# A bank for each PSUM use, full-shape transposes of the probabilities, and gathers with waits of their own

## The chip, the cores and the metric

The kernel runs on all 8 cores of one Trainium2 chip, each with its eighth of the batch; the cores exchange nothing. The metric is device time in microseconds, of the slowest core. TensorE (PE) multiplies, VectorE (DVE) and ScalarE (ACT) work elementwise and reduce, GpSimd (POOL) multiplies elementwise and issues the gathers of table rows, SyncE (SP) only issues DMAs.

## The reference, cut to what matters

A recommender: 2048 samples, each of 39 tokens (13 numbers and 26 categories) of 64 features, three attention layers of two heads, then one logit for each sample.

```python
num_emb = num_features[:, :, None] * W_num[None] + b_num[None]
cat_emb = cat_tables[jnp.arange(NUM_CAT), cat_features]      # 26 tables of 1250 rows
x = jnp.concatenate([num_emb, cat_emb], axis=1)              # (2048, 39, 64) float32
for l in range(3):
    Q, K, V = (x @ wq.T), (x @ wk.T), (x @ wv.T)             # two heads of 32
    attn = softmax(einsum('bqhd,bkhd->bhqk', Q, K) / sqrt(32))
    x = einsum('bhqk,bkhd->bqhd', attn, V) @ wo.T + x @ wres.T
y = sigmoid(x.reshape(2048, -1) @ W_final.T + b_final)
```

## The kernel before, in words

Each core has 256 samples. Three samples side by side (`J`) are a row of 117 tokens (`TOK`), two such rows lie on the two halves of the 128 partitions (`T`, 64 features each), and two groups of that kind (`G`) form a chunk of 12 samples. There are 43 groups and so 22 chunks, the last with one group (`groups_in`, `rows_in`).

For each chunk and layer, TensorE makes the keys, with W_Q folded in (`project_keys`, L391, bank `ps_key`), the scores (`score`, L437, two banks `ps_s`), the values with W_O folded in (`project_values`, L402, two banks `ps_val`), the skip product x·W_Res (`skip_into`, L447) and, adding onto it, attention times values (`mix_values`, L456). Ahead of the mix the probabilities must be turned, with samples' keys on the partitions: `turn_probs` (L425) multiplies blocks of 39 rows by the identity, 16 products for each chunk and layer. `ps_ty` is a tile of two banks; the skip and mix results (`ps_y`) have the first 234 columns of its second bank, and the turned probabilities have columns from 234 on in both. A float32 matmul shows as two instructions in the trace, a transpose as one. The last layer has no values: `project_worth` (L413) gives each key token its part of the logit, and POOL multiplies it by the exponentials (`multiply_worth`, L307).

VectorE takes the maxima (L746), subtracts them (L753), sums the exponentials (L727), inverts (L733) and scales (`probabilities`, L739). For the last layer it sums POOL's product (`head_logits`, L767), multiplies by the inverse (`head_means`, L774) and adds the two heads (`add_heads`, L779). ScalarE copies everything from PSUM to SBUF (L631), takes the exponentials (L679) and copies the turned probabilities three times, each with the mask of one sample (`spread`, L670). POOL also multiplies numbers by their weights and adds the bias (L278, L288), multiplies the skip part (`multiply_skip`, L297), and gathers: `gather_main` (L247) takes two thirds of a chunk's category tokens, `gather_rest` (L255) the remaining third of two chunks at once. `turn` (L378 to L383) transposes the gathered tokens, with full array shape.

Each engine runs its instructions in the order written. The loop over `STEPS` is a pipeline by hand: in one step layer 0 works on chunk `this`, layer 1 on the chunk before it, layer 2 on the one before that, and `worth` on a still older one. Every engine has its own order of these parts. Semaphores for each layer (`s_done`, `p_ready`, ...) count chunks; the variables `keys_taken`, `turned_taken` and so on tell TensorE when a bank is free. `turn_probs` waits for `r_done`, the end of its own `skip_into`, as both write `ps_ty`. POOL issues up to three gathers a step, the first and third behind a wait on `val_done[0]` and `s_done[2]`. Ahead of the loop the index arithmetic runs on VectorE and TensorE, and the products of the weights are made.

Of the kernel before, what the change touches and what calls it, by code (L numbers as in the profile page):

```python
# [18 lines left out]
P = 128  # L19
# [5 lines left out]
J = 3  # L25
# [4 lines left out]
QROWS = HALF + F  # L30
GROUP = T * J
# [19 lines left out]
AHEAD, PAST = 3, 4  # L51
STEPS = range(-AHEAD, CHUNKS + PAST)


# [5 lines left out]
def rows_in(c):  # L60

    return HALF * (groups_in(c) - 1) + F


def recsys_attention(nc, num, cat, tables, w_key, w_val, wres_t, w_fin, b_fin, out):
    with ExitStack() as ctx:
# [51 lines left out]
        x = [sb(f"x{n}", [P, 2, G, TOK]) for n in range(L)]  # L118
        keys = [sb(f"keys{n}", [P, G, J, H, F]) for n in range(L)]
        vals = [sb(f"vals{n}", [TOK, T, G, H, E]) for n in range(L - 1)]  # L120
        probs = [[sb(f"probs{n}", [QROWS, T, H, J, F])] for n in range(L - 1)]
        probs.append([sb(f"probs{L - 1}_{k}", [QROWS, T, H, J, F]) for k in range(2)])
        top = [sb(f"top{n}", [QROWS, T, H, J]) for n in range(L)]
        den = [sb(f"den{n}", [QROWS, T, H, J]) for n in range(L)]
        inv = [sb(f"inv{n}", [QROWS, T, H, J]) for n in range(L)]
        mix = [sb(f"mix{n}", [TOK, T * H, J, G, F]) for n in range(L - 1)]

        worth = sb("worth", [QROWS, T, H, J, F])
        gain = sb("gain", [QROWS, T, H, J, F])
        skip = sb("skip", [P, G, J, F])  # L130
        num_h = sb("num_h", [QROWS, T, H, J])
        part_h = sb("part_h", [QROWS, T, H, J])
        partial = sb("partial", [QROWS, T, CHUNKS, J])
# [3 lines left out]
        ps_key, ps_x = bank("ps_key"), bank("ps_x")  # L137


        ps_ty = ctx.enter_context(nc.psum_tensor("ps_ty", [P, G, 512], F32))  # L140
        ps_y = ps_ty[:, 1, :]
# [43 lines left out]
        inv_ready = each_layer("inv_ready")  # L185
# [9 lines left out]
        part_done = sem("part_done")  # L195
        fin_done = sem("fin_done")
# [6 lines left out]
        TURNED = G * TOK + G * TOK % 2  # L203
# [3 lines left out]

        def chunks_at(i):

            return [i - lag if 0 <= i - lag < CHUNKS else None for lag in range(-AHEAD, PAST + 1)]  # L210

        def tokens_of(n, c):

            return x[n][:, c % 2, 0:groups_in(c)].rearrange("p g x -> p (g x)")

        def probs_of(n, c):

            return probs[n][c % len(probs[n])]
# [5 lines left out]
        with nc.Block() as block:  # L224
# [17 lines left out]
            def _(pool):  # L242
# [17 lines left out]
                def gather_next(i, k):  # L260

                    m, odd = (i + 3) // 2, (i + 3) % 2
                    if 1 <= m < PAIRS:
                        if odd == 0:
                            if k < 2:
                                gather_main(2 * m, k)
                            else:
                                gather_rest(m, 0)
                        elif k == 0:
                            gather_rest(m, 1)  # L270
                        else:
                            gather_main(2 * m + 1, k - 1)
# [18 lines left out]
                def multiply_skip(c):  # L291

                    pool.wait_ge(x_ready[last_l], c + 1)
                    if c:
                        pool.wait_ge(skip_summed, c)
                    ng = groups_in(c)
                    nc.gpsimd.tensor_tensor(skip[:, 0:ng].rearrange("p g j f -> p (g j) f"),  # L297
                                            x[last_l][:, c % 2, 0:ng].rearrange("p g (j f) -> p (g j) f", j=J),
                                            skip_w[:].unsqueeze(1).to_broadcast([P, ng * J, F]), ALU.mult).then_inc(skip_ready, 1)

                def multiply_worth(c):
                    pool.wait_ge(val_ready[last_l], c + 1)
                    pool.wait_ge(exp_ready[last_l], c + 1)
                    if c:
                        pool.wait_ge(num_done, c)
                    rows = rows_in(c)
                    nc.gpsimd.tensor_tensor(gain[0:rows].rearrange("p t h j k -> p (t h j k)"),  # L307
                                            probs_of(last_l, c)[0:rows].rearrange("p t h j k -> p (t h j k)"),
                                            worth[0:rows].rearrange("p t h j k -> p (t h j k)"), ALU.mult).then_inc(gain_ready, 1)
# [29 lines left out]
                for t in range(T):  # L339
                    gather_main(1, t)  # L340

                for i in STEPS:
                    ahead3, ahead2, ahead1, this, past1, past2, past3, past4 = chunks_at(i)

                    if this is not None:
                        pool.wait_ge(val_done[0], this + 1)
                    gather_next(i, 0)
                    if ahead2:
                        multiply_numbers(ahead2)
                        add_bias(ahead2)  # L350
                    gather_next(i, 1)
                    if past2 is not None:
                        multiply_skip(past2)
                    if past3 is not None:
                        multiply_worth(past3)
# [577 lines left out]
```

## Time and profile before

| | us |
|---|---|
| median of three runs | 271.3 |
| lowest and highest | 269.31, 273.31 |
| span of the profiled execution, slowest core | 267.4 |
| span, fastest core | 261.4 |

The profiled execution has no time of its own on record beside its span; the median of the runs is 3.9 us above the span. The span goes from the first to the last instruction of a core. In the rows further down, PE are TensorE's matmuls and PEld its weight loads, a shape such as 64*64 is the part of the array that is used (rows * columns), `out<-in` names the tiles, and what stands in brackets behind an instruction is the idle time before it and what ended it.

### The profile page before, as it was taken

The numbers are of one execution on the slowest core, as the hardware profiler recorded it, in microseconds if no ns is written. First come the engines' busy times: TensorE is split into PE (matmuls) and PEld (weight loads), VectorE is DVE, ScalarE is ACT, GpSimd is POOL, SyncE is SP. The second block draws the span as 40 slices with busy tenths as digits, with TensorE's granted clock in tenths as the row PEclk, the third lists the DMA queues.
The fourth block names the chain that finished last, engine by engine and source line by source line (L and its number), as shares of the span: only waits on it lengthen the run. The fifth ranks groups of instructions, "written<-read, shape, count | busy, mean of one in ns | idle before, by whom it ended". The sixth has DMA issues, their size and how long they took to land.

```text
span 267.4 us, 12443 instructions; the slowest of 8 cores (261.4 to 267.4 us)
## 1 busy us (share of the span) xinstructions
PE 231.8 (87%) x5457; PEld 182.4 (68%) x5457; DVE 210.8 (79%) x432; ACT 176.3 (66%) x398; POOL 134.9 (50%) x166
## 2 busy tenths in 40 slices
PE   5785879999999999999999999999999999877431
PEld 5653657787777777777777777778778678656321
DVE  3513456799999999999999999999999988893561
ACT  0024348878778778878868878877877877864320
POOL 4775416459448458458458457467467232022030
PEclk9999999999999999999999999999999999997655
DMA  3010000000000000000000000000000000000000
GB/s 73 16 22 12 4 12 13 13 13 10 10 13 10 10 10 13 12 12 13 10 10 13 10 10 14 10 10 15 11 10 13 6 2 5 2 2 2 0 5 0
DMA packets 3100, 3.06 MB, mean 11 GB/s; under 512 B 1918, under 2 KB 2060, under 8 KB 3046
## 3 DMA queue, kind: packets, MB, share of 16 engines
q0 software_dynamic: 2112, 1.77, 3.6%
q8 instruction: 44, 0.72, 1.2%
q1 hardware_dynamic: 686, 0.28, 0.7%
q10 hardware_dynamic: 248, 0.20, 0.3%
q14 instruction: 10, 0.08, 0.1%
HBM read 2.24 MB, written 0.00 MB: 8 GB/s over the span
## 4 chain that ended last, share of the span: by engine, by line
PE 50%; DVE 37%; ACT 4%; issue 4%; DMA 2%; POOL 0%; DVEq 0%; ACTq 0%
PE ps_ty L456 11%; PE ps_s L437 10%; PE ps_key L391 10%; DVE probs L753 8%; DVE partial L779 8%; DVE top L746 8%; PE ps_ty L425 7%; PE ps_val L402 5%; DVE probs L739 4%; DVE den L727 4%; ACT mix L670 3%; DVE inv L733 2%; PE ps_ty L447 2%; PE ps_x L378 2%; DVE partial_skip L761 1%
## 5 line engine op out<-in xcount | busy, mean ns | idle before, releaser
L670 ACT ACTIVATE mix<-ps_ty,same 117x312 f32<-117x312 f32 (+1 forms) x132 | 58.5, 516 | 26.8 <-PE ps_ty L425 26.8
L247 POOL DMA_INDIRECT tok_main<-in_tables,row_main x44 | 52.4, 1191 | 43.5 <-PE ps_val L402 33.8
L391 PE MATMUL ps_key<-x,key_w 64*64 64x234 f32 (+1 forms) x528 | 67.8, 368 | 0.9 <-ACT x L631 0.9
L746 DVE TENSOR_REDUCE top<-ps_s 103x12 f32<-103x468 f32 (+1 forms) x66 | 42.1, 638 | 20.9 <-PE ps_s L437 19.1
L631 ACT ACTIVATE keys<-ps_key 128x468 f32<-128x468 f32 (+1 forms) x66 | 37.4, 567 | 26.9 <-PE ps_key L391 26.9
L727 DVE TENSOR_REDUCE den<-probs 103x12 f32<-103x468 f32 (+1 forms) x66 | 41.8, 633 | 12.9 <-ACT probs L679 9.2
L456 PE MATMUL ps_ty<-mix,vals 117*64 117x117 f32 x688 | 45.8, 274 | 4.8 <-ACT mix L670 4.5
L425 PEld LDWEIGHTS ps_ty<-ident,probs 39*64 39x64 f32 (+1 forms) x1376 | 31.4, 132 | 23.0 <-issue 22.2
L391 PEld LDWEIGHTS ps_key<-x,key_w 64*64 64x64 f32 x528 | 42.6, 139 | 6.3 <-issue 1.4
L456 PEld LDWEIGHTS ps_ty<-mix,vals 117*64 117x64 f32 x688 | 36.1, 138 | 15.6 <-issue 14.5
L425 PE MATMUL ps_ty<-ident,probs 39*64 39x39 f32 (+1 forms) x1376 | 35.4, 224 | 12.8 <-DVE probs L739 10.8
L437 PE MATMUL ps_s<-keys,x 64*39 64x78 f32 x1548 | 43.0, 236 | 2.4 <-issue 2.3
L753 DVE TENSOR_TENSOR probs<-ps_s,top 103x468 f32<-103x468 f32 (+1 forms) x66 | 42.6, 645 | 2.3
L679 ACT ACTIVATE probs<-probs 103x468 f32<-103x468 f32 (+1 forms) x66 | 39.1, 593 | 5.4 <-DVE probs L753 5.3
L255 POOL DMA_INDIRECT tok_rest<-in_tables,row_rest x22 | 22.0, 998 | 37.4 <-PE ps_val L402 34.4
L437 PEld LDWEIGHTS ps_s<-keys,x 64*39 64x39 f32 x1548 | 32.0, 115 | 10.9 <-issue 8.1
L402 PE MATMUL ps_val<-val_w,x 64*53 64x128 f32 (+1 forms) x688 | 33.2, 284 | 0.3 <-issue 0.3
L297 POOL TENSOR_TENSOR skip<-x,skip_w 128x234 f32<-128x234 f32 (+1 forms) x22 | 14.6, 663 | 33.7 <-ACT x L631 33.2
L739 DVE TENSOR_TENSOR probs<-probs,inv 103x468 f32<-103x468 f32 (+1 forms) x44 | 28.4, 645 | 1.5
L307 POOL TENSOR_TENSOR gain<-probs,worth 103x468 f32<-103x468 f32 (+1 forms) x22 | 25.9, 1180 | 3.2 <-ACT probs L679 3.2
L447 PE MATMUL ps_ty<-x,res_w 64*64 64x234 f32 (+1 forms) x176 | 27.2, 367 | 0.0
L631 ACT ACTIVATE vals<-ps_val 117x512 f32<-117x512 f32 (+1 forms) x44 | 25.9, 588 | 0.0
(86 smaller groups left out, 233.7 us busy)
## 6 DMA issues: line engine op xcount, KB each, us to landing
tok_main<-in_tables,row_main POOLq DMA_INDIRECT x44
tok_rest<-in_tables,row_rest POOLq DMA_INDIRECT x22
key_in<-in_w_key ACTq DMA_DIRECT2D x1, 144.0 KB, 2.8
val_in<-in_w_val SPq DMA_DIRECT2D x1, 144.0 KB, 4.0
res_w<-in_wres_t SPq DMA_DIRECT2D x2, 32.0 KB
num_in<-in_num ACTq DMA_DIRECT2D x1, 52.4 KB
fin_in<-in_w_fin SPq DMA_DIRECT2D x1, 41.8 KB
cat_sb<-in_cat SPq DMA_DIRECT2D x1, 27.1 KB
```

Source lines behind the costliest of these rows:

```text
L247: pool.indirect_dma_start(out=tok_main[:, c, t, :], out_offset=None, in_=tab_rows, in_offset=bass.IndirectOffsetOnAxis(ap=row_main[:, c, t ...
L391: last = nc.tensor.matmul(ps_key[half, h * G * TOK:h * G * TOK + groups_in(c) * TOK], key_w[half, n, h, :], tokens_of(n, c)[half], start=T ...
L402: last = nc.tensor.matmul(ps_val[first:end, t, g * H * E:(g + 1) * H * E], x[n][half, c % 2, g, first:end], val_w[half, n, :, :].rearrange ...
L425: last = nc.tensor.matmul(ps_ty[first:end, g, k:k + F], probs[n][0][rows, t, h, :, :].rearrange("p j k -> p (j k)")[:, first:end], ident[r ...
L437: last = nc.tensor.matmul(to[:, :, j, :], x[n][half, c % 2, g, j * F:(j + 1) * F], keys[n][half, g, j, :, :], start=True, stop=True, skip_ ...
L456: last = nc.tensor.matmul(ps_y[E * t:E * (t + 1), g * TOK:(g + 1) * TOK], vals[n][:, t, g, h, :], mix[n][:, t * H + h, :, g, :], start=Fal ...
L631: return nc.scalar.activation(to, of, ACT.Copy)
L670: last = nc.scalar.activation(mix[n][:, :, j, 0:groups_in(c), :].rearrange("p n g q -> p g n q"), ps_ty[0:TOK, 0:groups_in(c), TURNED:TURN ...
L679: nc.scalar.activation(probs_of(n, c)[0:rows], probs_of(n, c)[0:rows], ACT.Exp, scale=SCALE).then_inc(exp_ready[n], 1)
L727: nc.vector.tensor_reduce(den[n][0:rows].rearrange("p t h j -> p (t h j)"), probs_of(n, c)[0:rows].rearrange("p t h j k -> p (t h j) k"), ...
L746: nc.vector.tensor_reduce(top[n][0:rows].rearrange("p t h j -> p t (h j)"), ps_s[0:rows, :, 0:J * H * F].rearrange("p t (r k) -> p t r k", ...
L753: nc.vector.tensor_tensor(probs_of(n, c)[0:rows].rearrange("p t h j k -> p t (h j) k"), ps_s[0:rows, :, 0:J * H * F].rearrange("p t (r k) ...
```

## The change

- The turned probabilities have a bank of their own (`ps_t`), the skip and mix results another (`ps_y`). `turn_probs` becomes one transpose for each half and head, of all 104 rows (`TURN_ROWS`) with the identity: four for each chunk and layer. Row 103 of `probs`, which no softmax writes, is zeroed once. The wait for `r_done` moves from `turn_probs` to `mix_values`.
- The layers swap the partition halves (`half_of`): the skip product of a layer goes from one half to the other. It is written between the keys of head 0 and of head 1 (`project`).
- Buffers `x`, `keys`, `vals`, `probs`, `mix`, `worth`, `gain` and `skip` have two or four copies each.
- `head_means` and `add_heads` are taken out of the loop. Sums go to `num_all` and `den_all`; one reciprocal and one multiplication over 20 chunks run in the step after the 20th, another pair for the last two chunks at the end, and TensorE adds the heads.
- All chunks, the last too, are computed with two groups.
- POOL's loop has a new order; each gather in it has its own wait, and two gathers of a chunk that stood side by side are apart, though two gathers of neighbouring chunks can still follow each other.
- The order of the parts in the loops of TensorE, ScalarE and VectorE is new, and the oldest part (`worth`) lies one step further back on POOL.
- In the start the exponential's table is loaded by a one-column activation, the index copy for the rest gathers stands ahead of the clearing of `ps_s` and most other memsets, the products of the output weights go to `ps_y` and stand before the first token transposes.

```diff
-                            k = TURNED + (t * H + h) * F
-                            for g in range(groups_in(c)):
-                                rows = slice(HALF * g, HALF * g + F)
-                                for first, end in TILES:
-                                    last = nc.tensor.matmul(ps_ty[first:end, g, k:k + F],
-                                                            probs[n][0][rows, t, h, :, :].rearrange("p j k -> p (j k)")[:, first:end],
-                                                            ident[rows, rows], start=(g == 0), stop=True, skip_group_check=True)
+                            k = (t * H + h) * P
+                            last = nc.tensor.transpose(ps_t[0:TOK, k:k + TURN_ROWS],
+                                                       probs[n][:, c % 2, t, h, :, :].rearrange("p j k -> p (j k)"),
+                                                       ident[0:TURN_ROWS, 0:TURN_ROWS])
...
+        def half_of(n, t):
+            side = (t + n) % 2
+            return slice(E * side, E * (side + 1))
...
+                def project(i, keys=None, skip=None):
+                    for c in at(i, keys[1]) if keys else []:
+                        keys_of_head(keys[0], c, 0)
+                    for c in at(i, skip[1]) if skip else []:
+                        skip_into(skip[0], c)
+                    for c in at(i, keys[1]) if keys else []:
+                        keys_of_head(keys[0], c, 1)
```

The new order of TensorE (`at(i, lag)` is chunk `i - lag`, if there is one):

```diff
+                for i in range(CHUNKS + 4):
+                    for c in at(i, 1):
+                        score(0, c)
+                    project(i, keys=(1, 2), skip=(1, 3))
+                    for c in at(i, 4):
+                        project_worth(c)
+                    for c in at(i, 3):
+                        mix_values(1, c)
+                    for c in at(i, 2):
+                        score(1, c)
+                    for c in at(i, 0):
+                        turn_tokens(c)
+                    for c in at(i, 1):
+                        project_values(0, c)
+                    project(i, keys=(2, 3))
+                    for c in at(i, 1):
+                        turn_probs(0, c)
+                    for c in at(i, 2):
+                        project_values(1, c)
+                    project(i, keys=(0, 0), skip=(0, 1))
+                    for c in at(i, 3):
+                        score(2, c)
+                    for c in at(i, 1):
+                        mix_values(0, c)
+                    for c in at(i, 2):
+                        turn_probs(1, c)
```

ScalarE's new order in a step: `exponentials(0)`, `take_worth`, `take_y(1)`, `take_x`, `take_values(0)`, `take_keys(2)`, `exponentials(1)`, `spread(0)`, `take_keys(0)`, `take_values(1)`, `exponentials(2)`, `take_y(0)`, `spread(1)`, `take_keys(1)`. VectorE's: `maxima(0)`, `subtract(0)`, `sums(0)`, `invert(0)`, `maxima(1)`, `probabilities(0)`, `subtract(1)`, `skip_logits`, `head_logits`, `sums(1)`, `invert(1)`, `probabilities(1)`, `maxima(2)`, `subtract(2)`, `sums(2)`. POOL's loop:

```diff
+                for i in range(CHUNKS + 9):
+                    for c in at(i, 4):
+                        if c > 1:
+                            add_bias(c)
+                    for c in at(i, 9):
+                        multiply_worth(c)
+                    for c in at(i, 8):
+                        multiply_skip(c)
+                    for k in at(i, 1):
+                        if k >= 5:
+                            pool.wait_ge(key_done[1], k - 4)
+                        gather_next(k, 2)
+                    for k in at(i, 0):
+                        if k >= 7:
+                            pool.wait_ge(key_done[2], k - 6)
+                        gather_next(k, 1)
+                    for c in at(i, 3):
+                        if c > 1:
+                            multiply_numbers(c)
+                    for k in at(i, 2):
+                        if k >= 4:
+                            pool.wait_ge(den_ready[1], k - 3)
+                        gather_next(k, 0)
```

## Rows read from the trace of the kernel before

**Rows 1.** The page's line of busy time, share and instructions by engine.
```profile
...
PE 231.8 (87%) x5457; PEld 182.4 (68%) x5457; DVE 210.8 (79%) x432; ACT 176.3 (66%) x398; POOL 134.9 (50%) x166
...
```

**Rows 2.** Busy time of each engine in three steps, with clock and DMA.
```profile
...
39.43:49.13 9.70, 9.52 (x250) 7.57 (x251) 7.08 (x14) 7.75 (x18) 4.99 (x6) 1.00 0.07 13
...
149.79:159.90 10.11, 9.73 (x252) 7.69 (x252) 9.49 (x19) 8.02 (x18) 6.12 (x7) 1.00 0.06 11
220.47:230.16 9.69, 9.26 (x238) 7.49 (x239) 8.52 (x19) 7.61 (x19) 1.90 (x2) 1.00 0.01 3
...
```

**Rows 3.** The chain of waits in order: start us, us, what.
```profile
...
154.05 0.66 DVE top L746
...
155.38 1.31 DVE partial L779
...
158.30 0.56 DVE den L727
...
159.15 0.66 DVE probs L739
...
```

**Rows 4.** POOL's instructions in time: start us, us, engine, line, operation.
```profile
...
155.47 1.18 POOL L307 TENSOR_TENSOR gain<-probs,worth 103x468 f32<-103x468 f32 x1
...
```

**Rows 5.** Groups by line, 130 to 200 us: count, busy us, mean ns, idle before.
```profile
...
L670 ACT ACTIVATE mix<-ps_ty,same 117x312 f32<-117x312 f32 x42 | 18.8, 522 | 6.6 <-PE ps_ty L425 6.6
...
L779 DVE TENSOR_TENSOR partial<-part_h 103x6 f32<-103x6 f32 x7 | 9.8, 1404 | 0.0
...
```

**Rows 6.** TensorE's products in time, from 155.6 to 161.9 us.
```profile
...
155.64 0.61 PE L437 MATMUL ps_s<-keys,x 64*39 64x78 f32 x24
156.05 0.99 PE L391 MATMUL ps_key<-x,key_w 64*64 64x234 f32 x8
156.97 1.02 PE L456 MATMUL ps_ty<-mix,vals 117*64 117x117 f32 x16
157.93 0.61 PE L413 MATMUL ps_val<-x,out_w 64*39 64x117 f32 x16
158.45 0.61 PE L437 MATMUL ps_s<-keys,x 64*39 64x78 f32 x23
...
159.90 0.62 PE L425 MATMUL ps_ty<-ident,probs 39*64 39x39 f32 x31 [0.38 <-DVE probs L739]
160.32 0.30 PE L402 MATMUL ps_val<-val_w,x 64*53 64x128 f32 x2
...
160.79 0.98 PE L391 MATMUL ps_key<-x,key_w 64*64 64x234 f32 x8
...
```

**Rows 7.** TensorE's products in time, from 151.5 to 154.4 us.
```profile
...
151.60 0.31 PE L378 MATMUL ps_x<-ident,tok_main 104*128 104x104 f32 x1
151.74 0.25 PE L380 MATMUL ps_x<-ident,tok_rest 104*128 104x104 f32 x1
151.83 0.23 PE L383 MATMUL ps_x<-ident,tok_num 78*128 78x78 f32 x1
152.00 1.02 PE L456 MATMUL ps_ty<-mix,vals 117*64 117x117 f32 x16
...
153.53 0.61 PE L447 MATMUL ps_ty<-x,res_w 64*64 64x234 f32 x4
153.95 0.75 PE L391 MATMUL ps_key<-x,key_w 64*64 64x234 f32 x5
154.35 0.25 PE L425 MATMUL ps_ty<-ident,probs 39*53 39x39 f32 x2
...
```

**Rows 8.** All engines' instructions in time, in the start.
```profile
...
13.15 1.28 ACT L631 ACT_TABLE_LOAD   x1 [13.15 <-PE ps_x L383]
...
14.96 1.83 PE L391 MATMUL ps_key<-x,key_w 64*64 64x234 f32 x8 [0.46 <-ACT x L631]
...
20.07 0.65 DVE L753 TENSOR_TENSOR probs<-ps_s,top 103x468 f32<-103x468 f32 x1
...
21.37 0.64 DVE L727 TENSOR_REDUCE den<-probs 103x12 f32<-103x468 f32 x1 [0.66 <-ACT probs L679]
...
```

More of the change, by code:

```diff
@@ L125, in recsys_attention @@
[L125 to L133, printed above, removed]
+        x = [sb(f"x{n}", [P, 4, G, TOK]) for n in range(L)]
+        keys = [sb(f"keys{n}", [P, 2, G, J, H, F]) for n in range(L)]
@@ L340, in _ @@
                     gather_main(1, t)
[L342 to L355, printed above, removed]
-                    if past2 is not None:
-                        pool.wait_ge(s_done[2], past2 + 1)
-                    gather_next(i, 2)
+                multiply_numbers(1)
+                add_bias(1)
+                for i in range(CHUNKS + 9):
[21 more added lines that the diff above has]
+                        gather_next(k, 0)
                 for k in range(4):
@@ new lines, in skip_into @@
+                def skip_into(n, c):
+                    pe.wait_ge(x_ready[n], c + 1)
+                    if c == 0:
+                        pe.wait_ge(res_loaded, 16 * T)
+                    wait(*held["y"])
+                    for t in range(T):
+                        half = half_of(n, t)
+                        last = nc.tensor.matmul(ps_y[half_of(n + 1, t), 0:G * TOK], res_w[half, n, :], tokens_of(n, c)[half],
+                                                start=True, stop=False, skip_group_check=True)
+                    last.then_inc(r_done[n], 1)
+                    held["y"] = (x_ready[n + 1], c + 1)
@@ new lines, in project, with project_values @@
+                def project(i, keys=None, skip=None):
[5 more added lines that the diff above has]
+                        keys_of_head(keys[0], c, 1)
+                def project_values(n, c):
+                    wait(*held["values"])
+                    for g in range(G):
+                        for t in range(T):
+                            half = half_of(n, t)
@@ L428, in turn_probs @@
                     last.then_inc(t_done[n], 1)
+                    held["turned"] = (mix_ready[n], c + 1)
                 def score(n, c):
+                    pe.wait_ge(key_ready[n], c + 1)
+                    wait(*held["scores"])
                     for j in range(J):
-                        for g in range(groups_in(c)):
+                        for g in range(G):
                             for t in range(T):
-                                half = slice(E * t, E * (t + 1))
+                                half = half_of(n, t)
```

494 lines of the change are left out of this document (203 added, 291 removed).

## The prediction, written before the changed kernel was run

> **What bounds the kernel now.** I read the page's busy shares first: TensorE 87% of the span, VectorE 79%, ScalarE 66%, POOL 50% [rows 1]. They do not tell which of the first two bounds. Next come three single steps of the loop (a step is one pass of all three layers, each on another chunk), cut where the first product of `turn_probs(1)` starts [rows 2]. An early step takes 9.70 us, a middle one 10.11 and a late one 9.69. In the 9.7 us steps TensorE is busy 9.3 to 9.5 us and VectorE 7.1 to 8.5; in the 10.11 us step VectorE rises to 9.49. From 39.43 to 230.16 there are 19 steps in 190.73 us, 10.04 each.
>
> The chain of waits shows what the middle steps add: maxima at 154.05, the subtraction, then 1.31 us in `add_heads` [rows 3]. That instruction works on 103x6 numbers, yet takes 1.40 us on average [rows 5]. It ends at 156.69 and the POOL multiply `multiply_worth` at 155.47 + 1.18 = 156.65 [rows 4]: it waits until POOL is done. So there are two limits: TensorE's list at about 9.7, and above it a VectorE path that the blocked 6-number addition makes 0.4 longer.
>
> **The change, part by part.** *Head sums.* `head_means` and `add_heads` leave the loop, and the layer 2 reciprocal with them; two batches do the work after it. VectorE loses that 1.40 us a step and two operations on 103x12 numbers. The first alone [rows 5] covers the excess of 10.11 over 9.70, so this edit by itself is worth about 0.4 us in some 16 steps, 6 us. More it can't give, since TensorE is next.
>
> *TensorE's list.* I add slots, from the first start of a group to the first start of the next [rows 6]: score 0.41, keys 0.92 in front of another array shape, mix 0.96, worth 0.52, turned probabilities 0.42, values 0.47. Two keys groups stand in front of an equal shape in the new order; between 151.83 and 152.00 a product of 78 columns and a change of shape take 0.17, of which I put 0.09 on the change, so such a keys slot is 0.83. Three token transposes of full shape start 0.14 and 0.09 apart and take 0.40 in all [rows 7].
> - Skip products: 0.42 each now (153.53 to 153.95) [rows 7]. New, they are set between the two heads of a keys group and go to the two quadrants of the array that the keys leave free, as the layers swap sides. The row for it: products of `turn_probs(0)` start at 154.35 while the keys of 153.95 still run [rows 7]. I take them as hidden, saving 0.84 a step; the other bound is nothing.
> - Turned probabilities: 32 instructions of 39 columns become four transposes of 104 columns. At 0.09 each (the spacing of rows 7) they need 0.36 and 0.11 to change shape: 0.47, against 0.42. No gain; bounds 0.35 and, with the first spacing for each, 0.70.
> - Shape changes: the new order has nine a step, the old five. Each is about 0.09.
> - The old order's wait for its own `skip_into` ahead of `turn_probs(1)` goes; the new wait stands before the mix, long after.
>
> In the new order: score 0.41, keys and skip 0.83, worth 0.52, mix 0.96, score 0.50, tokens 0.36 (mean of two and three transposes), values 0.47, keys 0.92, turn 0.47, values 0.47, keys and skip 0.83, score 0.50, mix 0.96, turn 0.47. Sum 8.67 us.
>
> *VectorE's loop.* Start to start [rows 3, 8]: maxima to a dependent subtraction 0.66, subtraction to sums across ScalarE's exponential 1.30 (20.07 to 21.37), an operation that depends on nothing new 0.56, a reciprocal the 0.29 from 158.86 to 159.15. Layer 0's sums follow its subtraction directly, layer 1's have two reductions between. The fifteen operations in the new order: 2 x 0.66 + 1.30 + 2 x 0.29 + 0.30 (the short skip sum, taken like a reciprocal) + 9 x 0.56 = 8.5 us. It fits under 8.67 only just.
>
> *ScalarE's loop.* It is busy 8.02 us a step [rows 2], and the change takes nothing from it. Its three spreading copies take 18.8/14 = 1.34 us [rows 5], so the other twelve operations average (8.02 - 2.68)/12 = 0.45. In the new order the layer 2 keys, an exponential, `spread(0)`, two copies, an exponential, a copy and `spread(1)` run in one row, 6 x 0.45 + 2.68 = 5.4 us; the next layer 1 mix waits for it, and from that mix to the end of the layer 2 keys TensorE needs 0.96 + 0.50 + 0.36 + 0.47 + 0.92 = 3.2. With hand-offs of 0.1 to 0.2 twice the loop closes at 8.9. Three loops at 8.5 to 8.9 that lend each other no slack: I take **9.0 us a step**, bounds 8.67 and 9.51 (skip not hidden).
>
> *POOL.* `multiply_numbers`, `add_bias`, the skip and worth multiplies and three gathers in two steps' alternation stay, 6.12 us a step [rows 2]. Each gather now has a wait of its own (layer 1 sums, layer 1 keys, layer 2 keys). Behind it queue `add_bias`, `multiply_worth` and `multiply_skip`. The latest is the gather behind the layer 1 sums, at about 6.9 of a step in the layout above; it and the bias, at POOL's mean of 6.12/7 = 0.9 each, end at 8.7, and the transpose of those tokens comes 3 us after. The gathered rows themselves are wanted a step later. Cover 3 us, priced nothing; without it the excess goes onto every step.
>
> *Start.* The table load of 1.28 us at 13.15 lies on the way to the first keys [rows 8] and is now done ahead; the products of the output weights, which follow the first token transposes now, move before them, and I give them half of that. Net gain 0.6. Ahead of the index copy go two memsets and later six others; the copy waits for TensorE anyway. The first two steps, where the groups follow each other one by one, I take as 0.7 shorter each. Together 2 us, bounds 0 and 4.
>
> *End.* After 230.16 come 37.3 us, much of it a chain of single operations. Layer 1's probabilities no longer stand behind the maxima and subtraction of layer 2, 0.66 + 0.56 = 1.2 us by rows 3; the keys of layer 1 come first in their step instead of after other groups, 2 to 3 us; against it the last chunk is now done with two groups, which lengthens its mixes and keys by about 1. Net 3 us less, bounds 0 and 6.
>
> **Sum.** 19 x (10.04 - 9.0) = 19.8, start 2, end 3: 24.8 us of the 267.4 us span, leaving 242.6. The runs' median of 271.3 is 3.9 above that span, which I add: 246.5, said as **247 us**.
>
> **Where the trace and the Trainium skill are weighed.** The row shows full-shape transposes running in a loop whose granted clock is 1.00 [rows 2, 7], though only some 0.4 us of each step. "TensorE: Matmul & The Clock Gate", in Part 4: PE-mode transpose, says that transposes do not count as work for the full clock; by that rule a step with 1.2 us of them could lose it. That would be the last rival below. The other: `add_heads` waits for POOL [rows 3, 4]. "GPSIMD Engine Reference", 1. Specifications, has the two engines contend when a VectorE instruction has two SBUF inputs; the trace agrees. The row that could suffer next is `probabilities`, which has two.
>
> **The rivals.** *Skip not hidden.* For: the instructions between two keys heads have to pass a queue, and only a few products were seen to start out of their place. Against: they did start. TensorE's sum is 8.67 + 0.84 = 9.51, the total 267.4 - 10.1 - 5 + 3.9 = 256. Chance 0.2.
>
> *A new collision.* `multiply_worth` (1.18) or `multiply_skip` falls on `probabilities`, as it did on `add_heads`. For: POOL's place in the step is given by waits I can only place within half a microsecond. Against: in my layout they run under maxima, subtraction and sums, which keep their 0.66 us in the old trace [rows 3], the maxima at 154.05 among them. Price up to 0.7 a step: 9.7, total 260. Chance 0.12.
>
> *No change that can be measured* (within 2% of 271.3, about what a measurement of this kernel can tell from none). A handoff in the new order, most likely the layer 0 exponential behind the layer 1 keys copy on ScalarE, gives a step of 9.9 or more: (10.04 - 9.9) x 19 + 2.5 gets to 266. For: all four engines are near full. Chance 0.07.
>
> *Slower.* The transposes and waits let the granted clock of TensorE fall to 1.2 GHz inside the loop. What its work costs there I take from the first keys, 1.83 us against 0.99 [rows 6, 8]; each microsecond of loop at the low level loses 0.46 of itself. My gain of 25 is gone after 54 us at it, and past 66 the kernel is over 2% slower; the whole loop at it gives steps of 8.67 x 1.85 = 16 and about 380. Against: TensorE has work in 8.7 of 9.0 us. Chance 0.03.
>
> **Chances and range.** My own case 0.58 (244 to 251, and down to 240 for a step of 8.7), skip 0.2, collision 0.12, none 0.07, slower 0.03. Faster by over 2%: 0.90; within: 0.07; slower: 0.03. The range leaves out the lowest corner and all from 261 up: 239 to 261.
>
> **What would show it.** The step, from one layer 1 turn to the next, at 9.0 with TensorE busy over 95% of it; skip products that start inside keys groups (wrong if the keys and skip slot is over 1.1 us); the turn's slot at 0.47; no 1.4 us instruction on VectorE, `probabilities` still at 0.65 us, and ScalarE's idle time nearly gone. `add_bias` done microseconds before its transpose. I am wrong if the step stays above 9.6, if POOL's waits stand ahead of token transposes, or if the granted clock in the loop is below 1.00.

## The result: no gain on half of the chip

The changed kernel takes **271.0 us** (median of 14 runs, 269.2 to 272.9) against 269.6 of the kernel before in the same session (268.6 to 273.3): a ratio of 1.006, 95% interval 1.003 to 1.009. Forecast was 247 us, range 239 to 261. The profiled run took 272.9 us for a span of 271.2. All ratios and intervals leave out the few runs in which the cores of one die were slowed as a whole at a lower clock (one of e2's four, 286.3 us, is the largest).

The page of the slowest core, number 5: its first lines, the chain by engine, and three groups (count, busy us and mean ns, idle time before and its releaser).

```profile
span 271.2 us, 10093 instructions; the slowest of 8 cores (243.6 to 271.2 us)
...
PE 225.0 (83%) x4337; PEld 177.3 (65%) x4337; DVE 188.1 (69%) x373; ACT 183.9 (68%) x399; POOL 127.7 (47%) x166
...
PE 73%; DVE 15%; issue 5%; ACT 3%; another core or an unknown queue 2%; DMA 1%; DVEq 0%
...
L240 POOL DMA_INDIRECT tok_main<-in_tables,row_main x44 | 44.9, 1020 | 72.0 <-PE ps_key L394 58.3
L695 DVE TENSOR_REDUCE top<-ps_s 103x12 f32<-103x468 f32 x66 | 42.0, 637 | 45.3 <-PE ps_s L474 39.3
...
L474 PE MATMUL ps_s<-keys,x 64*39 64x78 f32 x1584 | 50.2, 239 | 18.7 <-DVE probs L701 16.4
...
```

Against [rows 1] TensorE, VectorE and POOL are busy for less time, VectorE by 23 us, ScalarE for 8 us more, and the span is longer. The maxima (L695) wait 39 us for TensorE's scores and the scores 16 us for VectorE. The first line says where to look: one core needs 243.6 us. The spans core by core (us, mean granted TensorE clock):

```profile
core 0: 243.6 us, clock 0.978
...
core 5: 271.2 us, clock 0.964
...
die 0 (median of its cores): 244.2 us, clock 0.976
die 1 (median of its cores): 266.9 us, clock 0.970
```

The same program on the same amount of work takes 244 us on one die and 267 on the other, at nearly the same clock. It is so in all 14 runs: 242 to 247 us on cores 0 to 3 and 259 to 271 on cores 4 to 7. The prediction's own sign of being wrong, a step above 9.6 us, shows on one die only. One step (from one layer 1 turn to the next) on core 0 and on core 5, with the columns of [rows 2]:

```profile
133.85:143.05 9.20, 9.07 (x197) 7.24 (x195) 7.90 (x16) 8.12 (x19) 5.67 (x8) 1.00 0.05 11
```

```profile
133.65:143.86 10.21, 9.21 (x198) 7.38 (x196) 8.06 (x15) 8.29 (x19) 5.68 (x8) 1.00 0.04 9
```

9.20 us is the step that was forecast at 9.0; 10.21 is as long as before [rows 2]. Busy times hardly differ: core 5 waits for 1.0 us more. Where, the instructions in time show (start, us, engine, idle before and its releaser). First core 0, then core 5, each around the last of layer 2's scores:

```profile
132.27 0.58 PE L474 MATMUL ps_s<-keys,x 64*39 64x78 f32 x20
...
132.54 1.02 POOL L248 DMA_INDIRECT tok_rest<-in_tables,row_rest  x1 [0.33 <-DVE den L679]
...
133.14 0.63 DVE L695 TENSOR_REDUCE top<-ps_s 103x12 f32<-103x468 f32 x1
```

```profile
132.07 0.58 PE L474 MATMUL ps_s<-keys,x 64*39 64x78 f32 x20
...
132.34 1.02 POOL L248 DMA_INDIRECT tok_rest<-in_tables,row_rest  x1 [0.33 <-DVE den L679]
...
132.70 1.02 PE L489 MATMUL ps_y<-mix,vals 117*64 117x117 f32 x16
...
133.79 0.65 DVE L695 TENSOR_REDUCE top<-ps_s 103x12 f32<-103x468 f32 x1 [0.78 <-PE ps_s L474]
```

The scores of 132.07 have ended at 132.65, VectorE is free at 133.01, and the maxima start at 133.79. In between a gather runs on POOL, 132.34 to 133.36. TensorE itself does not stop: its next products, the mix, start at 132.70. The semaphore events of the trace give the rest. An instruction that is done raises a semaphore that others wait for, and this increment has a time of its own in the trace. The one that TensorE's last product (start 132.41) carries comes at 133.77, 1.36 us after that product starts; on core 0 it comes 0.31 after. Put together over the run, increments of TensorE that come over 0.45 us after the start of their product number 6 or 7 on each of cores 0 to 3, with 1.5 to 2.1 us of lateness in sum, and 76 to 94 on cores 4 to 7, with 45 to 63 us. Most of them come some 0.4 us after the gather that covers them has ended. Not every increment that falls due within a gather is late: on core 5, from 45 us on, it is 32 of 63 (by over 0.1 us). The scores of layer 2, due 0.35 us into a gather, are late in all 17; the turned probabilities of layer 0, due 0.3 us into one, come on time in all 15. What tells the two apart is not known. Increments of VectorE and ScalarE are not late.

The chain of waits of core 5 puts this down as long products of line 474 (start, us, what):

```profile
132.24 1.53 PE ps_s L474 x19
...
133.79 0.66 DVE top L695
...
134.47 0.66 DVE probs L701
...
135.26 0.62 PE ps_s L474 x24
```

That is how 73% of the chain can be TensorE's on a core where TensorE is busy for less time than before.

The start is hit harder. POOL on core 5, where gathers of later chunks stand back to back:

```profile
18.03 0.98 POOL L240 DMA_INDIRECT tok_main<-in_tables,row_main  x1 [0.27 <-issue]
19.29 0.98 POOL L240 DMA_INDIRECT tok_main<-in_tables,row_main  x1 [0.27 <-issue]
...
24.29 1.46 POOL L240 DMA_INDIRECT tok_main<-in_tables,row_main  x1 [0.27 <-issue]
```

VectorE's first maxima on core 5 and ScalarE's first copy of values there, then the first maxima on core 0:

```profile
21.32 0.65 DVE L695 TENSOR_REDUCE top<-ps_s 103x12 f32<-103x468 f32 x1 [6.05 <-remote]
...
28.85 0.60 ACT L593 ACTIVATE vals<-ps_val 117x512 f32<-117x512 f32 x1 [5.31 <-remote]
```

```profile
17.75 0.65 DVE L695 TENSOR_REDUCE top<-ps_s 103x12 f32<-103x468 f32 x1 [2.81 <-PE ps_s L474]
```

On core 5 the first scores' increment comes 3.6 us after its product starts (17.68), that of the first values 9.7 (19.14). The first step takes 12.1 to 15.5 us on cores 4 to 7 and 8.5 to 9.3 on cores 0 to 3, the second 10.5 to 11.5 and 8.7 to 9.1.

The kernel before has the same delays, milder and, in its profiled run, on cores 0 to 3: 28 to 46 late increments there, 11 to 26 us in sum, and 6 on each of the others. Its first two steps took 10.5 and 9.9 us on cores 0 to 2, against 9.1 and 8.1 on cores 5 to 7. In the sessions of the experiments, on three chips, it was cores 4 to 7 in both kernels.

### The profile page after: what moved, and what is told of

Its sections match the earlier page's. It is cut to its first block, busy times and chain, and to the rows that moved or that the text cites. A ratio compares the mean times of both kernels' runs of the same rounds, so it can differ in the third digit from the quotient of the medians.

```text
span 271.2 us, 10093 instructions; the slowest of 8 cores (243.6 to 271.2 us)
## 1 busy us (share of the span) xinstructions
PE 225.0 (83%) x4337; PEld 177.3 (65%) x4337; DVE 188.1 (69%) x373; ACT 183.9 (68%) x399; POOL 127.7 (47%) x166
## 4 chain that ended last, share of the span: by engine, by line
PE 73%; DVE 15%; issue 5%; ACT 3%; another core or an unknown queue 2%; DMA 1%; DVEq 0%
PE ps_s L474 21%; PE ps_key L394 18%; PE ps_y L489 10%; PE ps_val L430 9%; PE ps_t L459 6%; DVE top L695 5%; DVE probs L701 5%; PE ps_val L446 3%; PE ps_x L379 2%; PE ps_y L409 1%; ACT mix L626 1%; ACT keys L593 1%; DMA cat_sb<-in_cat 1%; DVE inv_all L722 1%
## 5 line engine op out<-in xcount | busy, mean ns | idle before, releaser
L695 DVE TENSOR_REDUCE top<-ps_s 103x12 f32<-103x468 f32 x66 | 42.0, 637 | 45.3 <-PE ps_s L474 39.3
L394 PE MATMUL ps_key<-x,key_w 64*64 64x234 f32 x528 | 68.6, 376 | 0.9 <-issue 0.5
L626 ACT ACTIVATE mix<-ps_t,same 117x312 f32<-117x312 f32 x132 | 59.0, 521 | 2.4 <-PE ps_t L459 1.9
L593 ACT ACTIVATE keys<-ps_key 128x468 f32<-128x468 f32 x66 | 37.8, 573 | 29.6 <-PE ps_key L394 29.3
L489 PE MATMUL ps_y<-mix,vals 117*64 117x117 f32 x704 | 47.1, 276 | 4.8 <-ACT mix L626 3.0
L489 PEld LDWEIGHTS ps_y<-mix,vals 117*64 117x64 f32 x704 | 37.7, 140 | 13.5 <-issue 13.5
L631 ACT ACTIVATE probs<-probs 103x468 f32<-103x468 f32 x66 | 39.6, 600 | 5.9 <-issue 5.7
L701 DVE TENSOR_TENSOR probs<-ps_s,top 103x468 f32<-103x468 f32 x66 | 42.5, 643 | 1.5
L459 PE MATMUL ps_t<-ident,probs 104*117 104x104 f32 x176 | 29.8, 293 | 7.1 <-DVE probs L689 7.0
L593 ACT ACTIVATE vals<-ps_val 117x512 f32<-117x512 f32 x44 | 26.7, 607 | 11.5 <-PE ps_val L430 6.2
L459 PEld LDWEIGHTS ps_t<-ident,probs 104*117 104x117 f32 x176 | 22.1, 186 | 18.2 <-DVE probs L689 12.2
L689 DVE TENSOR_TENSOR probs<-probs,inv 103x468 f32<-103x468 f32 x44 | 28.8, 654 | 0.8
```

What stands on the lines that cost most here:

```text
L394: last = nc.tensor.matmul(ps_key[half, h * G * TOK:(h + 1) * G * TOK], key_w[half, n, h, :], tokens_of(n, c)[half], start=True, stop=True, ...
L459: last = nc.tensor.transpose(ps_t[0:TOK, k:k + TURN_ROWS], probs[n][:, c % 2, t, h, :, :].rearrange("p j k -> p (j k)"), ident[0:TURN_ROWS ...
L489: last = nc.tensor.matmul(ps_y[half_of(n + 1, t), g * TOK:(g + 1) * TOK], vals[n][:, c % 2, t, g, h, :], mix[n][:, c % 2, t * H + h, :, g, :],
L593: return nc.scalar.activation(to, of, ACT.Copy)
L626: last = nc.scalar.activation(mix[n][:, c % 2, :, j, :, :], turned, ACT.Copy, scale=same[0:TOK, j:j + 1])
L631: nc.scalar.activation(probs_of(n, c), probs_of(n, c), ACT.Exp, scale=SCALE).then_inc(exp_ready[n], 1)
```

## The experiments

Theory A: a gather that POOL executes holds up TensorE's increments on one die; the new order has no slack for it. In e1, e2, e6, e9, e10 and e11 the chunks after the first two are computed from other rows than their own, so the output is not the reference's. Times are medians; the ratio is to the kernel before, on the same chip; the spans are those of the profiled run.

| run | us | ratio, 95% interval | spans, cores 0 to 3 / 4 to 7 |
|---|---|---|---|
| e1 change, no gathers in the loop | 250.2 | 0.925 (0.916 to 0.933) | 245 to 246 / 244 to 249 |
| e2 before, no gathers in the loop | 261.2 | 0.967 (0.956 to 0.978) | 256 to 259 / 257 to 259 |
| e3 two gathers moved | 256.9 | 0.951 (0.941 to 0.961) | 242 to 245 / 249 to 255 |
| e4 first gathers spaced | 266.4 | 0.989 (0.978 to 1.001) | 242 to 246 / 260 to 264 |
| e5 both | 252.7 | 0.934 (0.930 to 0.938) | 243 to 247 / 247 to 251 |
| e6 as e1, skip apart | 249.7 | 0.923 (0.915 to 0.931) | 245 to 249 / 245 to 247 |
| e7 before, head sums out | 265.8 | 0.984 (0.979 to 0.989) | 258 to 260 / 262 to 264 |
| e8 old gates | 273.2 | 1.010 (1.004 to 1.016) | 248 to 249 / 269 to 273 |
| e9 as e1, sides kept | 260.4 | 0.968 (0.962 to 0.974) | 257 to 258 / 258 |
| e10 one gather a step | 261.9 | 0.972 (0.966 to 0.979) | 243 to 244 / 257 to 261 |
| e11 plain DMAs | 247.3 | 0.920 (0.913 to 0.928) | 243 to 245 / 243 to 245 |

**No gathers (e1, e2).**

```
-  pool.indirect_dma_start(out=tok_main[:, c, t, :], ...)
+  if c < 2: pool.indirect_dma_start(out=tok_main[:, c, t, :], ...)   # tok_rest the same, m < 1
```

> The changed kernel with the gathers of chunks 2 and later left out (their waits stay; the token transposes read the rows of chunks 0 and 1 again, so the output is not the reference's). Theory A, gathers issued by POOL hold up TensorE's semaphore increments on one die: without them both dies do what cores 0 to 3 do now, steps of 9.15 us on all eight cores, span 244 at most, time about 246 to 248 against 271 with them. Rival B, one die is slower for a reason that has nothing to do with the gathers (the new order, the transposes, its place on the chip): cores 4 to 7 stay at 10.0 to 10.2 us a step in the first 17 steps and the time at 268 to 272.

> The kernel before with the gathers of chunks 2 and later left out in the same way. Theory A: the four cores whose increments were late, 11 to 26 us of lateness summed over the run, come down to what the other four have; as most of it lay beside other work, and the other die takes 261 to 265, the time falls to 261 to 265, by 2 to 4%. The distance to the changed kernel without gathers is then what the new order is worth, about 18 us. Rival B: no change of time beyond what POOL's own time gives, 268 to 271.

Rival B falls: without gathers both dies have a median of 245.5 us and steps of 9.21. Theory A's range was missed by 2 us (250.2 for 246 to 248): leaving the gathers out does not give quite the step of an undisturbed core, 9.15, and why is not known. For the kernel before, theory A's number came (261.2), but partly by luck, and the distance to the changed kernel is 11 us and not the 18 expected: taking POOL's gathers out also freed `add_heads` from its collision with `multiply_worth` [rows 3, 4]. It takes 0.51 us there and not 1.40, and the step fell from 10.1 to 9.7, which e7 below puts at 4.8 us. In all the gathers cost 8.4 us in the old kernel and 21 in the new one; of the 8.4 the late increments can be only what is left, some 4.

**Gathers elsewhere (e3, e4, e5).**

```
-  if k >= 4: pool.wait_ge(den_ready[1], k - 3)
+  if k >= 5: pool.wait_ge(s_done[2], k - 4)       # k = 4 as before
   gather_next(k, 0)
   ...
-  multiply_skip(c)                                # moved behind gather_next(k, 2)
```

> The changed kernel with two of the three gathers of a step moved: the one behind layer 1's sums waits for the layer 2 scores instead (it starts after their increment and not 0.07 us before their last product), and the one behind layer 1's keys is issued ahead of the skip multiply, so that it starts at the keys' increment, 0.3 us earlier, and ends before the layer 1 mix. Theory A: the score(2) increment on the slow die comes 0.3 us after its last product starts and not 1.36, the mix's at 0.3 and not 0.68; a step there takes 9.2 to 9.6 instead of 10.1, so 17 steps give 9 to 15 us; the first two steps, 12 to 15 and 10.5 to 11.5 us, stay. Time 257 to 263. The other die stays at 244. Rival B: 268 to 272. Rival C, what counts is that POOL gathers at all, wherever in the step (data traffic or the landing of rows): the step stays near 10.1, 268 to 272.

```
+  main(2,0) main(2,1) rest(1,0) rest(1,1), numbers and bias of 2
+  wait val_done[0] >= 1: main(3,0); wait t_done[0] >= 1: main(3,1)
+  wait s_done[0] >= 2: rest(2,0); wait val_done[0] >= 2: rest(2,1)
+  wait val_done[1] >= 1: main(4,0); wait t_done[1] >= 1: main(4,1)
+  ... main(5,0) behind s_done[0] >= 3, main(6,1) behind val_done[0] >= 3
```

> The changed kernel with the gathers of chunks 2 to 5 spaced in the first steps: four before the first scores, the others one by one behind increments of TensorE, where now eleven or so stand back to back from 12 to 27 us. Theory A: on the slow die the first increments (the scores' 3.6 us late, the values' 9.7) are at most about 1 us late each, the first step takes 9 to 11 us instead of 12 to 15 and the second 9 to 10 instead of 10.5 to 11.5: 4 to 7 us less there, 264 to 267; the other die stays at 244 to 246. Rival B: no change, 268 to 272.

```
e5 = e3, and e4 with: only main(2,0) main(2,1) rest(1,0) ahead;
+  val_done[0] >= 1: rest(1,1) main(3,0); t_done[0] >= 1: main(3,1); key_done[0] >= 2: rest(2,0)
+  key_done[1] >= 1: rest(2,1); val_done[0] >= 2: main(4,0); val_done[1] >= 1: main(4,1)
+  s_done[0] >= 3: main(5,0); key_done[1] >= 2: main(5,1); val_done[0] >= 3: main(6,1)
```

> The changed kernel with both edits, the two gathers of a step moved and the first gathers spaced, now more evenly over the first three steps. Theory A (gathers hold TensorE's increments on one die): the gains add up, 271 - 14 (gates, measured at 256.9) - 5 (spacing, measured at 266.4) = 252, 249 to 254; the slow die's first step at 9 to 11 us, its other steps at 9.25 to 9.35, and the other die at 244 to 246. Rival: the two act on the same delays, and nothing is added to the gates alone, 256 to 258.

All three came close to theory A's numbers: e3 at 256.9 for 257 to 263, e4 at 266.4 for 264 to 267, e5 at 252.7 for 249 to 254. e4 alone can't be told from the kernel before (interval 0.978 to 1.001); its gain is read from the first steps. Core 5 of e3, the same place as above:

```profile
142.50 0.58 PE L476 MATMUL ps_s<-keys,x 64*39 64x78 f32 x20
...
143.33 0.64 DVE L697 TENSOR_REDUCE top<-ps_s 103x12 f32<-103x468 f32 x1
143.44 1.02 POOL L248 DMA_INDIRECT tok_rest<-in_tables,row_rest  x1 [0.96 <-PE ps_s L476]
```

The gather now starts behind the scores' increment, the maxima wait for nothing, and the step is 9.3 us on core 5 and 9.2 on core 4. Its increments are as late as ever in sum (59 us on core 5 against 63): what is late now is layer 0's mix, layer 1's values and the layer 1 mix, which have slack. So the count of late increments does not tell the price; which one it is does. One part of the expectation missed: issuing the second gather 0.3 us earlier did not free the layer 1 mix, whose increment still comes 0.69 after its last product starts. In e4 the first step on core 5 fell from 15.5 to 11.1 us and the second from 11.3 to 9.1; the gathers that were pushed out of them bunch in the third, 12.0. e5 spreads them more evenly and adds the two: **252.7 us, 6.6% faster than the kernel before** and, as the changed kernel's ratio was 1.006, about 7% faster than that.

**One gather (e10).**

```
-  if k < 2: return
+  if k < 2 or part: return         # tokens read the rows of chunks 0 and 1
```

> The changed kernel with one of the three gathers of a step kept, the one behind layer 1's sums, which starts 0.07 us before the last product of layer 2's scores; the other two are left out, and the transposes read the rows of chunks 0 and 1 again. Theory A: on one die that one increment is 1.36 us late and not 0.3, which costs 0.65 us a step as in the changed kernel: 9.8 to 9.9 there against 9.2 on the other die, and with the first steps nearly undisturbed the time is 250 + 16 x 0.65 = 260, 258 to 263. Rival, it takes the whole row of gathers to hold TensorE up: 250 to 253.

Two rows of core 5, and the stretches up to the start of the maxima and behind it, with the columns of [rows 2]:

```profile
132.08 1.02 POOL L240 DMA_INDIRECT tok_main<-in_tables,row_main  x1 [1.52 <-DVE den L680]
...
133.49 0.65 DVE L696 TENSOR_REDUCE top<-ps_s 103x12 f32<-103x468 f32 x1 [0.73 <-PE ps_s L475]
```

```profile
132.08:133.49 1.41, 1.36 (x35) 1.06 (x25) 0.68 (x1) 1.41 (x4) 1.38 (x2) 1.00 0.00 0
133.49:134.40 0.91, 0.56 (x4) 0.39 (x4) 0.88 (x2) 0.84 (x3) 0.61 (x2) 1.00 0.16 29
```

The increment comes 1.3 us after its product starts in each of 17 steps, and 0.3 after in the five that have no gather. One instruction of 1.02 us, on an engine that is not on the chain of waits, costs 9.98 - 9.16 = 0.83 us a step (core 5 against core 0) and 15.6 us between the dies' median spans; the 0.65 expected was the delay of the maxima in the changed kernel, where the layer 1 mix is late as well. All three gathers together cost 1.0.

The last two lines also rule out the traffic of the gathered rows: up to the start of the maxima no byte has moved (DMA share 0.00). In all 17 steps the late increment comes 1.38 to 1.41 us after the gather starts, and the first packet of the gather only 1.59 to 1.73 after.

**Plain DMAs (e11).**

```
+  if c >= 2: pool.dma_start(tok_main[:, c, t, :], tab_rows[0:WIDE]).then_inc(main_in[c % 4], 16); return
   pool.indirect_dma_start(out=tok_main[:, c, t, :], ...)     # tok_rest the same
```

> The changed kernel with the gathers of chunks 2 and later replaced by plain DMAs of as many bytes, issued by POOL at the same places behind the same waits, reading the same rows of the tables each time (so the output is not the reference's). Theory A1: what holds TensorE's increments is the gather instruction, in which POOL makes the descriptors of each row for about 1 us; with plain DMAs both dies take 244 to 247 of span, 248 to 251 in all. Rival A2, it is the traffic of rows into SBUF, or any DMA that POOL issues: one die stays late, 262 to 272.

Core 5:

```profile
133.18 0.58 PE L480 MATMUL ps_s<-keys,x 64*39 64x78 f32 x20
133.45 0.58 POOL L252 DMA_DIRECT2D tok_rest<-in_tables  x1 [0.79 <-DVE den L685]
134.01 0.64 DVE L701 TENSOR_REDUCE top<-ps_s 103x12 f32<-103x468 f32 x1
```

The plain DMA starts 0.08 us before the last product, as the gather did, and the increment comes after 0.305 us. 52 increments fall due within such a DMA and none is late; this one comes at 133.84, before the DMA has ended on POOL. The time, 247.3 us, is a little under the 248 to 251 expected. So POOL's issuing of a DMA is not enough. "DMA: Bandwidth & Descriptors", in SWDGE vs HWDGE vs iDMA, of the Trainium skill has POOL's own software compute the descriptors of direct and indirect DMAs alike. If that work as such held the increments, e11 would have held them too, and it did not. What in the gather does it stays open. e11 differs from the changed kernel in more than one way: its DMA keeps POOL for 0.56 us and not 1.02, takes no row numbers, and reads the same 104 rows each time.

**Old gates in the new order (e8).**

```
+  wait val_done[0]: gather 0; numbers, bias; gather 1; skip; worth; wait s_done[2]: gather 2
```

> The changed kernel with the order of POOL's work and its waits as in the kernel before: one gather behind layer 0's values, one behind the numbers, one behind layer 2's scores, and none of the later gathers issued in a burst at the start. Theory A: the layer 2 scores' increment is no longer under a gather and the first increments are late by about 1 us at most, so the slow die gains most of what the gates and the spacing gave, 250 to 260. Rival: the new gates are not what made the slow die slow, 268 to 272. Rival: in the old order POOL's work waits for layer 2's scores and comes late for the token transposes or the head sums, both dies above 250.

Theory A's number fell: 273.2 us, just over the 268 to 272 of the first rival, whose reading is the right one. Its mechanism did not, as core 5 shows:

```profile
148.37 1.02 POOL L240 DMA_INDIRECT tok_main<-in_tables,row_main  x1 [0.18 <-issue]
...
149.82 0.65 DVE L691 TENSOR_REDUCE top<-ps_s 103x12 f32<-103x468 f32 x1 [0.56 <-PE ps_s L470]
...
151.68 1.02 POOL L240 DMA_INDIRECT tok_main<-in_tables,row_main  x1 [0.18 <-issue]
...
153.04 0.65 DVE L691 TENSOR_REDUCE top<-ps_s 103x12 f32<-103x468 f32 x1 [1.35 <-PE ps_s L470]
```

I had looked at gates and not at places. The gather behind the numbers falls on layer 2's scores; the one gated by those scores stands behind POOL's two multiplies and falls on layer 0's. The two maxima wait 0.56 and 1.35 us, and a step takes 10.6 (on cores 0 to 3 it takes 9.4). So my first reading, that the new gates had made the slow die slow, is wrong: it is the new order that has no slack there, and both sets of gates hit it.

**The terms of the sum (e6, e7, e9).**

```
e6   keys_of_head(.., 0); keys_of_head(.., 1); skip_into(..)     # was: 0, skip, 1
e7   before: den_all, num_all kept; invert, head_means, add_heads once, after the loop
e9   half_of(n, t):  side = t                                     # was (t + n) % 2
```

> The changed kernel without the gathers of chunks 2 and later (as in the first experiment), and with the skip products behind both heads of the keys and no longer between them. Prediction's step: they are hidden between the heads and cost 0.42 each when they are not, so the step goes from 9.2 to 10.0 us if TensorE sets it, and the time from 250 to 266. Rival: VectorE's and ScalarE's loops of 8.5 to 8.9 take part in setting the step, or the products run beside the keys behind them as well, and the time rises by 0 to 8 us only.

> The kernel before with one part of the change: the head means, the addition of the heads and the layer 2 reciprocal are out of the loop and done once over all chunks at the end (one batch, about 3 us of VectorE after the last sum, of which some 1.5 more than before). Prediction's step: VectorE's path loses the 0.4 us by which a middle step stands over TensorE's 9.7, 6 us in all, 263 to 265 for 269.6. Rival: VectorE's path is longer than TensorE's by more than that, or other work of the step moves up too, 255 to 261. Rival: the middle steps are long because of TensorE's late increments, and nothing changes, 268 to 271.

> The changed kernel without the gathers of chunks 2 and later (as in the first experiment), and with the sides of the array not swapped from layer to layer: the skip products then go to the same two quadrants of the array as the keys they stand between. Theory S: it is the swap of sides and not the place between two heads that hides the skip products (putting them behind both heads changed nothing, 249.7 against 250.2); each keys and skip slot grows by 0.3 to 0.42 us, one of the two lies on the loop that sets the step, so the step goes from 9.21 to 9.5 or 9.7 and the time to 256 to 261, to 266 if both count. Rival: the skip products are too short to matter anywhere in a step set by a loop over three engines, 249 to 252.

e6 is the rival's case, and more: nothing changes. e9 tells why. Core 0 of e9, the keys and skip slot, the one behind the first scores of a step:

```profile
133.53 0.60 PE L393 MATMUL ps_key<-x,key_w 64*64 64x234 f32 x4
133.92 0.60 PE L408 MATMUL ps_y<-x,res_w 64*64 64x234 f32 x4
134.32 0.36 PE L393 MATMUL ps_key<-x,key_w 64*64 64x234 f32 x1
```

The products go in turn, 0.39 for the first head and 0.40 for the skip. The same slot on core 0 of the changed kernel:

```profile
135.04 0.36 PE L409 MATMUL ps_y<-x,res_w 64*64 64x234 f32 x2
135.05 0.51 PE L394 MATMUL ps_key<-x,key_w 64*64 64x234 f32 x2
135.24 0.36 PE L409 MATMUL ps_y<-x,res_w 64*64 64x234 f32 x2
135.25 0.51 PE L394 MATMUL ps_key<-x,key_w 64*64 64x234 f32 x2
```

They run in pairs. It is the swap of sides that hides them, whether they stand between the heads or behind both; it is worth 9.75 - 9.21 = 0.54 us a step and 10.2 us in all (e9 against e1). "TensorEngine Tiling (Array Packing)", in Key Properties, of the Trainium skill says that different tiles of the array can load and multiply in parallel; these rows agree for the 64x64 quadrants.

e7 met the prediction's step: it went from 10.10 to 9.70 in the middle of the loop on every core, 4.8 us in all (270.6 to 265.8) for the 6 forecast.

## Why the prediction was wrong, by its own steps

**The step that failed is POOL's**: "Cover 3 us, priced nothing". It asked whether the gathers and biases come in time, and they do (e11 with the same waits: 247.3 us). It did not ask what else their place could touch, and no rival had it; the rival that came nearest, a collision of POOL, spoke of multiplies and VectorE. The late increments cost 0.8 to 1.0 us in each of some 16 steps and 6 to 9 us in the first two: cores 4 to 7 take 19 to 27 us more than the 244.2 of die 0, and the slowest of them sets the time. That is the whole of the forecast gain.

It could be seen in the trace of before. I read one core, the slowest, whose middle steps carry a delay that fell into slack, and took its first two steps (10.6 and 9.9 us) for what the first steps take. The cores' spans, 265.1 to 267.4 on one die and 261.4 to 265.5 on the other, ask for the same step to be read on both.

The other terms are read where the gathers do not disturb, core 0 after (243.6) against core 2 before (267.4). From layer 0's scores of chunk 0 to those of the last chunk it is 190.8 for 211.2 us, the start is 0.8 shorter and the end 2.6: 23.8 us, for 24.8 forecast. That closeness is in part luck. Core 2 lies on the die that was disturbed in the trace of before, and its first two steps, 20.5 us, are 3.3 us longer than those of core 5, on the other die. Against core 5 of that trace (263.9 us), so undisturbed against undisturbed, the change is worth 20.3 us, 16.9 of them in the loop.

- *The step.* 9.0 said, bounds 8.67 to 9.51; 9.15 measured on core 0. The three loops of the sum were not those that close it. In the chain of e1 (core 2, start, us, what) one step reads:

```profile
126.91 0.62 PE ps_s L473 x24
...
128.71 0.95 PE ps_y L488 x16
129.67 0.55 PE ps_s L473 x24
...
131.12 0.81 PE ps_key L393 x8
...
131.94 0.57 ACT keys L592
132.51 0.48 ACT probs L630
...
133.02 0.65 DVE den L678
...
133.96 0.74 DVE probs L688
134.69 0.57 DVE top L694
...
135.28 0.66 DVE probs L700
```

  5.0 us of TensorE from layer 0's scores to the layer 2 keys, 1.1 of ScalarE, 2.9 of VectorE, and then the next scores, which want the bank that the subtraction has just read: 9.16 us through three engines. The layer 2 scores come only 0.2 us before this loop wants them (increment at 132.92, maxima at 133.14 on core 0), so of an increment that is 1.0 us late 0.8 goes into the step: e10's 0.83.
- *Head sums.* 0.4 a step and 6 us said; 0.4 and 4.8 us measured (e7). The 1.4 us addition is gone, and probabilities on VectorE keep 0.65.
- *Skip products.* Hidden, as taken, but by the sides and not by their place (e6, e9), and worth 0.54 a step and not 0.84. That part of what TensorE saves is then spent waiting in the loop above is argued and not shown. The keys and skip slot is 0.8, under the 1.1 that would have spoken against it.
- *Turned probabilities.* Their slot takes 0.58 us where nothing is waited for (104.47 to 105.05 on core 0 of e1), inside the bounds but over the 0.47 taken and the 0.42 of before: a small loss of TensorE's time and no gain.
- *Start.* 2 us said, about 0.8 came. The last product of the first scores starts at 17.3 instead of 18.2, but the first two steps, 8.5 to 9.3 and 8.7 to 9.1, are together no shorter than the 9.1 and 8.1 that undisturbed cores took before.
- *End.* 3 said, 2.6 measured on these two cores. From the last scores of layer 0 on it takes 34.2 to 36.2 us on the eight cores of the changed kernel and 35.8 to 39.9 on those of the kernel before, 2 us less on average.
- *Granted clock.* 1.00 in the loop on both dies, with some 1.5 us of full-shape transposes in a step (two turns at 0.58 and the token transposes at 0.32). The rule that the prediction cites from "TensorE: Matmul & The Clock Gate" of the Trainium skill cost nothing here.

The chances were wrong too: 0.90 for faster rested on a list of rivals in which every resource but one was priced, and that one had been set to nothing.

## What to carry to other kernels

On a program of eight cores, compare one step on a core of each die before building a sum on the slowest core; equal busy times and unequal steps mean hand-offs that are late, and a sum of durations can't contain them. Where POOL gathers, list the increments of TensorE that fall within a gather or 0.4 us behind it, see which of them are late, and set each gather where what it covers has slack: behind the tightest increment, one at a time, and not in a burst at the start. The tighter a new order is, the more such a delay costs: it sets the dies 4 to 5 us apart in the old order and 23 in the new.

## What the runs showed of the hardware that I had not expected

While POOL executes an indirect DMA (1.0 us here), many of the semaphore increments that TensorE's matmuls carry are held on the four cores of one die, and most of these come some 0.4 us after its end. In e10 it is all 17 increments of the layer 2 scores, 1.38 to 1.41 us after the gather starts and before it has moved a byte; in the changed kernel it is 32 of the 63 that fall due within a gather on core 5 from 45 us on. Behind a row of gathers 0.3 us apart they were held for up to 9.7 us (the first values of the changed kernel, core 5). On the other die the same increments come 0.3 us after their product starts. Plain DMAs from POOL hold nothing on either. Which die it is was the same in both kernels in the three sessions of the experiments (cores 4 to 7) and the other one in the trace of before; why, and what in the gather does it, these runs leave open.
